# First layer of a four-layer adapted block: contraction pairs over seven banks, and one gather in four parts

**Profiler page.** The page is one execution under the profiler, slowest core; times in us unless marked ns, Lnnn a source line. Parts: engine busy times, 40 slices in busy tenths (PEclk is TensorE's granted clock), DMA queues, the critical chain, the costliest instruction groups (busy, mean ns, idle before and its releaser), DMA issues.

```text
span 247.1 us, 3461 instructions; the slowest of 8 cores (242.2 to 247.1 us)
## 1 busy us (share of the span) xinstructions
PE 231.2 (94%) x1348; PEld 203.5 (82%) x1348; DVE 161.7 (65%) x253; ACT 128.6 (52%) x213; POOL 16.2 (7%) x24
## 2 busy tenths in 40 slices
PE   6587999989999999999999999999999999999970
PEld 5376889878888888988888988889888888888970
DVE  2346896779866687657888657866856665564232
ACT  3436662568755566546777547755743333343010
POOL 7400360000000000000300000000000000000000
PEclk9999999999999999999999999999999999999996
DMA  5999599755865454444596445454653547300004
GB/s 112 210 280 298 199 289 289 307 174 171 261 247 172 170 172 170 170 170 172 164 301 215 172 171 172 170 170 170 194 199 137 204 159 267 121 3 0 0 3 170
DMA packets 8592, 44.43 MB, mean 180 GB/s; under 512 B 1056, under 2 KB 1968, under 8 KB 4224
## 3 DMA queue, kind: packets, MB, share of 16 engines
q1 hardware_dynamic: 7632, 40.37, 48.6%
q0 software_dynamic: 944, 3.84, 5.5%
HBM read 43.16 MB, written 1.05 MB: 179 GB/s over the span
## 4 chain that ended last, share of the span: by engine, by line
PE 78%; DMA 10%; DVE 6%; SPq 2%; ACT 2%; issue 1%; DVEq 0%; ACTq 0%
PE acc L746 73%; DMA raw<-in_weights 10%; PE proj L746 4%; DVE wlo L513 2%; SPq L259 1%; ACT whi L316 1%; DVE res L739 1%; SPq L255 1%; DVE res L611 1%; DVE res L615 0%; DVE bgu_f L522 0%; ACT rows_hi L316 0%; DVE x_both L513 0%; DVEq L109 0%; DVE r_gu L605 0%
## 5 line engine op out<-in xcount | busy, mean ns | idle before, releaser
L746 PE MATMUL acc<-x_both,whi 128*128 128x512 f32 (+1 forms) x424 | 148.1, 391 | 4.8 <-DVE x_both L513 4.8
L746 PE MATMUL acc<-x_both,wlo 128*128 128x256 f32 x408 | 115.6, 283 | 0.0
L513 DVE TENSOR_TENSOR wlo<-raw,whi 128x1024 fp32r<-128x1024 f32 (+2 forms) x76 | 88.7, 1167 | 34.1 <-ACT whi L316 34.1
L746 PEld LDWEIGHTS acc<-x_both,whi 128*128 128x128 f32 x424 | 79.9, 191 | 20.7 <-issue 5.0
L316 ACT ACTIVATE whi<-raw 128x1024 fp32r<-128x1024 f32 (+2 forms) x76 | 76.5, 1007 | 23.9 <-PE acc L746 13.7
L746 PEld LDWEIGHTS acc<-x_both,wlo 128*128 128x128 f32 x408 | 78.6, 193 | 1.3
L746 PE MATMUL acc<-act_both,whi 128*128 128x512 f32 (+1 forms) x189 | 59.9, 373 | 0.0
L746 PE MATMUL acc<-act_both,wlo 128*128 128x256 f32 x168 | 47.2, 281 | 0.0
L746 PEld LDWEIGHTS acc<-act_both,whi 128*128 128x128 f32 x189 | 34.2, 189 | 6.4
L746 PEld LDWEIGHTS acc<-act_both,wlo 128*128 128x128 f32 x168 | 31.8, 189 | 0.1
L316 ACT ACTIVATE x_both<-res 128x256 fp32r<-128x256 f32 (+2 forms) x20 | 9.2, 459 | 36.1 <-DVE res L628 17.1
(11 more groups left out here) (105 smaller groups left out, 128.4 us busy)
## 6 DMA issues: line engine op xcount, KB each, us to landing
raw<-in_weights SPq DMA_DIRECT2D x33, 1024.0 KB, 5.1
raw<-in_weights SPq DMA_DIRECT2D x4, 512.0 KB, 11.1
out_y<-res SPq DMA_DIRECT2D x3, 256.0 KB, 2.5
raw<-in_weights SPq DMA_DIRECT2D x4, 128.0 KB, 3.1
res<-in_x SPq DMA_DIRECT2D x2, 256.0 KB, 5.8
raw<-in_weights SPq DMA_DIRECT2D x2, 256.0 KB, 10.0
raw<-in_last_weights SPq DMA_DIRECT2D x1, 512.0 KB, 3.3
res<-in_x SPq DMA_DIRECT2D x1, 384.0 KB
```

The source lines that it names most:

```text
L513: return nc.vector.tensor_tensor(dst, src, hi.bitcast(F32), ALU.subtract)
L746: return pe.matmul(dst, stationary, moving, start=start, stop=stop)
```

**Starting point.**

| what | before |
|---|---|
| time, median of 3 runs | 247.81 us |
| span of the profiled execution, slowest core | 247.1 us (cores 242.2 to 247.1) |
| TensorE busy | 231.2 us (94%) |
| VectorE busy | 161.7 us (65%) |
| ScalarE busy | 128.6 us (52%) |
| DMA | 44.43 MB, mean 180 GB/s |

**Task.**

```python
# per core: x is 256 tokens x 1024; A*, B* are rank-16 factors picked by the batch's ids
x = x + (x @ W.T + b + 2.0 * (x @ A0[id0]) @ B0[id0])          # first layer
gate = x @ Wg.T + 0.5 * (x @ Ag[id1].T) @ Bg[id1].T            # 2752 wide
up   = x @ Wu.T + 0.5 * (x @ Au[id1].T) @ Bu[id1].T
act  = silu(gate) * up
x = x + (act @ Wd.T + 0.5 * (act @ Ad[id1].T) @ Bd[id1].T)
x = x + ((x @ B2[id2].T) @ A2[id2].T)
x = x + ((x @ B3[id3].T) @ A3[id3].T)
```

**Patch.** The contraction is cut in four pairs q of k tiles. For the pairs 0 to 2 the loops run over the output tiles 0 to 6, each with a bank of its own (`base`: three `acc` and the four `proj` banks); then pair 3 closes each tile in turn, with the rank-16 part, and tile 7 is done whole, last, in `acc[3]`, which `t0` had before it. All blocks of this layer are `thrice`. Weights come as 256-column slices of the same arrays (`W_PARTS` are (pair, first tile, end tile)), x in three parts. The high and low parts of the pairs 2 and 3 lie in `act_both`, which is free then. `t0` comes after pair 1. The gathers of A0 and B0 wait until all parts of pair 0 are split. The gather of `bgu_raw` is cut in four by columns, issued one by one later on. The projections are two matmuls of 256 columns into one accumulator in place of one of 512, so the sums of two halves (`rows_sum`) go away. The first units of the next layer are split in another order among the `x1` steps.

```diff
-EARLY = 3
+EARLY = KH // 2
-X_PARTS = [(0, 1), (1, 3), (3, 5), (5, 8)]
-W_PARTS = [(0, 0, 2), (0, 2, 4), (0, 4, 6), (0, 6, 8), (1, 0, 4), (1, 4, 8), (2, 0, 8), (3, 0, 8)]
+X_PARTS = [(0, 2), (2, 4), (4, 8)]
+PAIR = 2 * P
+LAST = KH - 1
+W_PARTS = [(0, 0, 1), (0, 1, 2), (0, 2, 4), (0, 4, LAST), (1, 0, 4), (1, 4, LAST), (0, LAST, KH),
+           (2, 0, 4), (2, 4, KH), (1, LAST, KH), (3, 0, 4), (3, 4, KH)]
+X_AFTER = {0: 0, 3: 1, 5: 2}
 def split_count(u):
-    if u <= W_PARTS[-1][0]:
-        return sum(w <= u for w, _, _ in W_PARTS)
-    return len(W_PARTS) + u - W_PARTS[-1][0]
+    if u < KH:
+        return 1 + max(n for n, (q, _, _) in enumerate(W_PARTS) if q == u // 2)
+    return len(W_PARTS) + u - KH + 1
-FIRST_ADD = 2
-WARM_UP = 14
+WARM_UP = 18
+T0_AFTER = 1
+A0_AFTER, B0_AFTER = 6, 9
...
+        base = [t[:, 0:TB] for t in acc[0:3] + proj + acc[3:4]]
+        t0, tgu, td, tuv = (t[:, 0:TB] for t in (acc[3], proj[0], proj[2], proj[0]))
...
+            for n, (q, a, b) in enumerate(W_PARTS):
+                if q >= RAWS:
+                    sp.wait_ge(split_done, split_count(2 * (q - RAWS) + 1))
+                for m in range(a, b, 2):
+                    halves = min(b - m, 2)
+                    src = weights[m // 2].rearrange("p (h c) -> p h c", h=2)
+                    sp.dma_start(base_raw(q, m, m + halves).rearrange("p (h c) -> p h c", h=halves),
+                                 src[:, m % 2:m % 2 + halves, q * PAIR:(q + 1) * PAIR]).then_inc(first_in[n], 16)
+                if n in X_AFTER:
+                    load_x(X_AFTER[n])
...
             pool.wait_ge(rows_known, 1)
+            pool.wait_ge(split_done, split_count(1))
             gather(G_A0, a0_raw[:], a0)
             gather(G_B0, b_raw[0:GRP], b0)
+            pool.wait_ge(split_done, split_count(2))
             gather(G_AGU, agu_raw[:], agu)
-            pool.wait_ge(split_done, split_count(4))
-            gather(G_BGU, bgu_raw[:], bgu)
+            pool.wait_ge(split_done, split_count(KH - 1))
+            pool.wait_ge(rows_known, 2)
+            gather_bgu(0)
             gather(G_AD, ad_raw[:], ad)
+            pool.wait_ge(factor_done, F_B0)
+            gather(G_BD, b_raw[:], bd)
+            pool.wait_ge(act_split, 1)
+            gather_bgu(1)
+            pool.wait_ge(act_split, 3)
+            gather_bgu(2)
...
+            pool.wait_ge(act_split, 6)
+            gather_bgu(3)
...
             for n in range(len(W_PARTS)):        # ScalarE; VectorE the same with *_lo
                 first_hi(n)
+                if n in X_AFTER:
+                    first_x_hi(X_AFTER[n])
+                if n == A0_AFTER:
                     a0_hi()
+                if n == B0_AFTER:
+                    b0_hi()
             round_rows(t0, T_0)
+            for m in range(LAST):
                 x1_round(m)
+                if m == 1:
+                    unit_hi(KH)
+            unit_hi(KH + 1)
+            agu_hi()
+            x1_round(LAST)
             bgu_hi(0)
+            unit_hi(KH + 2)
             round_rows(tgu, T_GU)
+            unit_hi(KH + 3)
...
+            for q in range(EARLY - 1):
+                pe.wait_ge(x_split, part_of(X_PARTS, 2 * q + 1) + 1)
+                for m in range(LAST):
+                    base_ready(q, m)
+                    base_block(q, m)
+                if q == T0_AFTER:
                     pe.wait_ge(factor_done, F_A0)
                     pe.wait_ge(zeroed, N_ZEROED)
+                    pe.wait_ge(x_split, len(X_PARTS))
                     for k in range(KH):
                         ins = project(t0, a_first[:, k, :], x_both[:, k], k == 0, k == KH - 1)
                     ins.then_inc(t_full, 1)
+            for m in range(KH):
+                for q in range(EARLY - 1 if m < LAST else 0, EARLY):
+                    base_ready(q, m)
+                    if m == LAST and q == 0:
+                        pe.wait_ge(rows_ready, T_0)
+                    base_block(q, m)
+                if m == 0:
+                    pe.wait_ge(factor_done, F_B0)
+                    pe.wait_ge(rows_ready, T_0)
+                mm(base[m], b_first[:, tile(m)], r0[:], stop=True).then_inc(group_done, 1)
```

More of the change, by code:

```diff
@@ L73, in ring_index @@
 def ring_index(u):
-    return u if u < U_DT else u - 1
+    return u if u < RING else u - (KH - RING) if u < U_DT else u - (KH - RING) - 1
 def group_count(f, up):
@@ L153, in adapted_layers @@
         r_uv = sb("r_uv", [P, TB], F32R)
-        rows_sum = sb("rows_sum", [P, TB], F32)
         rows_hi = sb("rows_hi", [P, TB], F32R)
@@ L164, in adapted_layers @@
         row_of = sb("row_of", [P, N_GATHERS], I32)
+        bgu_rows = sb("bgu_rows", [P, BGU_PARTS], I32)
+        bgu_rule = sb("bgu_rule", [P, 2, BGU_PARTS], I32)
         acc = [ctx.enter_context(nc.psum_tensor(f"acc{i}", [P, 2 * TB], F32)) for i in range(4)]
@@ L167, in adapted_layers @@
         out_bank = acc + [proj[1]]
-        t0, tgu, td = proj[0], proj[1], proj[2]
-        tuv = proj[0][:, 0:TB]
+        base = [t[:, 0:TB] for t in acc[0:3] + proj + acc[3:4]]
+        t0, tgu, td, tuv = (t[:, 0:TB] for t in (acc[3], proj[0], proj[2], proj[0]))
+        act_flat = act_both[:].rearrange("p f s n -> p (f s n)")
+        late_w = act_flat[:, 0:4 * KH * PAIR].rearrange("p (n c) -> p n c", n=4)
+        last_w = act_flat[:, 4 * KH * PAIR:4 * (KH + 1) * PAIR].rearrange("p (n c) -> p n c", n=4)
         fold_low_ps, fold_ps = proj[3][0:GRP - RANK, RANK:2 * RANK], proj[3][0:GRP, 0:RANK]
@@ L175, in adapted_layers @@
         x_in = [sem(f"x_in{k}") for k in range(len(X_PARTS))]
-        first_in = [sem(f"first_in{n}") for n in range(len(W_PARTS) + 2)]
+        first_in = [sem(f"first_in{n}") for n in range(len(W_PARTS))]
         raw_in = [sem(f"raw_in{s}") for s in range(RAWS)]
         scaled_ids = sem("scaled_ids")
+        bgu_ruled = sem("bgu_ruled")
         rows_known = sem("rows_known")
+        gathered_bgu = [sem(f"gathered_bgu{n}") for n in range(BGU_PARTS)]
         gathered = [sem(f"gathered{g}") for g in range(N_GATHERS)]
@@ L190, in adapted_layers @@
         x_split = sem("x_split")
-        x1_part = sem("x1_part")
         x1_done = sem("x1_done")
@@ L199, in adapted_layers @@
         t_full = sem("t_full")
-        t_low = sem("t_low")
-        t_whole = sem("t_whole")
         t_rounded = sem("t_rounded")
@@ L248, in raw_unit, with base_hi_lo, base_raw, unit_hi_lo @@
             return raw[:, (u // 2) % RAWS, (u % 2) * UNIT:(u % 2 + 1) * UNIT]
+        def base_hi_lo(q, a, b):
+            c = slice(a * PAIR, b * PAIR)
+            if q < RING // 2 and a == LAST:
+                return (last_w[:, 2 * q + n, :] for n in range(2))
+            if q < RING // 2:
+                return (t[:, 2 * q:2 * q + 2, :].rearrange("p r n -> p (r n)")[:, c] for t in (whi, wlo))
+            at = 2 * (q - RING // 2)
+            return (late_w[:, at + n, c] for n in range(2))
+        def base_raw(q, a, b):
+            return raw[:, q % RAWS, a * PAIR:b * PAIR]
+        def unit_hi_lo(u):
+            if u == U_DT:
+                return dt_hi[:], dt_lo[:]
+            return whi[:, ring_index(u) % RING, :], wlo[:, ring_index(u) % RING, :]
         @block.sync
@@ L255, in load_x @@
                 sp.dma_start(res[:, k, :], x[:, k, :]).then_inc(x_in[n], 16)
[L257 to L268, removed]
+            for n, (q, a, b) in enumerate(W_PARTS):
[8 more added lines that the diff above has]
+                    load_x(X_AFTER[n])
             for q in range(EARLY, N_LOADS):
                 s = q % RAWS
-                if q >= RAWS:
-                    sp.wait_ge(split_done, split_count(2 * (q - RAWS) + 1))
+                sp.wait_ge(split_done, split_count(2 * (q - RAWS) + 1))
                 if 2 * q + 1 < N_UNITS:
@@ L289, in gather, with gather_bgu @@
                     in_offset=bass.IndirectOffsetOnAxis(ap=row_of[0:rows, g:g + 1], axis=0)).then_inc(gathered[g], 16)
-            pool.dma_start(ids_rule_sb[:], ids_rule).then_inc(ids_in, 16)
+            def gather_bgu(n):
+                pool.indirect_dma_start(
+                    out=bgu_raw[:, n * BGU_COLS:(n + 1) * BGU_COLS], out_offset=None,
+                    in_=bgu.rearrange("r (n c) -> (r n) c", n=BGU_PARTS),
+                    in_offset=bass.IndirectOffsetOnAxis(ap=bgu_rows[:, n:n + 1], axis=0)
+                    ).then_inc(gathered_bgu[n], 16)
             pool.dma_start(bias_mask_sb[:], bias_mask).then_inc(bias_mask_in, 16)
+            nc.gpsimd.memset(bgu_rule[:, 0, :], BGU_PARTS).then_inc(bgu_ruled, 1)
+            for n in range(BGU_PARTS):
+                nc.gpsimd.memset(bgu_rule[:, 1, n:n + 1], n).then_inc(bgu_ruled, 1)
             for t in (a_first[:, :, GRP:P], b_first[:], r_gate[:], r_up[:], bgu_f[:, FULL * P:NF * P], fold_rows[:],
@@ L336, in bgu_hi @@
             def bgu_hi(n):
-                act.wait_ge(gathered[G_BGU], 16)
+                act.wait_ge(gathered_bgu[n], 16)
```

(161 more changed lines are left out.)

3 lines of the change are left out of this document (removed).

**Estimate beforehand.** The prediction took TensorE as full from 25 us and starved before. The first layer ending 1.5 us sooner, at 38.9 us, plus the 0.84 us wait saved gave together 2.3 us: 245.5 us, range 241 to 250.5.

**Outcome.** The edit cost 3.0% of the run time.

The changed kernel is slower: 1.0303 times the time of the kernel before (95% interval 1.0265 to 1.034), about 255.6 to 256.1 us against 248.15. In some executions of these kernels up to half of the cores ran at a lower granted clock (about 0.87 on cores 2 to 5 in the profiled execution of the changed kernel), so the times and ratios measured here leave such executions out, and its trace is read on cores 0, 1, 6 and 7, which span 250.8 to 253.6 us.

What follows compares the result with a forecast made beforehand.

Steps and rivals of the forecast that it cites:

- the path named for the other side: Start and next layer: gather takes 9.4 us again, TensorE idles over 7 us, VectorE delays another 2 us; about 251 us.
- the sum: First layer: A0 lands near 22.1 us, split 22.9, projection done 25.0, then 5.0, 5.9 and 3.0 us; ends at 38.9.
- wait for the projection rows: After the first layer: the 0.84 us wait for rows of the gate and up projections goes away.
- A0 waits until pair 0 is split: Start: gather of A0 waits for pair 0's last slice, behind all of x; 3 MB at about 220 GB/s, near 15.7 us.
- The gather's landing: First layer: the A0 gather takes 6.4 us, as the later gather did, so A0 lands near 22.1 us.
- TensorE has done pairs 0 and 1 near 17 us: First layer: TensorE finishes pairs 0 and 1 near 17 us, then stands in line behind A0.
- The stall at A0: First layer: TensorE waits for A0 once pairs 0 and 1 are done; without it the saving would be about 6 us.
- worst case: Start and next layer: TensorE idles over 7 us at A0, restarts slowly, next layer another 2 us later; about 251 us.
- the 8 matmuls in 8 to 12 us: Start of the old kernel: TensorE starves, holding only 8 matmuls while the DMA engines are 92% busy.
- the order of the splits gives slack: Switch of layers: the unit order gives slack, so the 0.84 us wait goes too.
- Afterwards TensorE has the same columns to do: After the first layer and the projection-row wait: TensorE's columns are unchanged, so all savings must come from those two places.

**Why the prediction was wrong.**

The forecast was 245.5 us with a range of 241 to 250.5, faster; the kernel takes about 256. The outcome was above even the path named for the other side, about 251 us.

**Main cause.** The loss lies foremost in the first layer, at two limits side by side: the gather of A0 is held back until pair 0 is split, with ScalarE and VectorE (which split the operands) in line behind it, and the weights come in pieces of 1 KB. With the gathers of A0 and B0 issued early alone the kernel took 256.3 us, with the weights laid out so that pieces are 1 to 4 KB alone 256.1, with both 251.1: the ratio to the kernel before falls from 1.0303 to 1.0107, 4.9 us, where each edit by itself gave nothing. The first layer then ends at 37.5 us (median), 2.7 us before the old kernel's 40.2; two costs elsewhere outweigh that, 1.9 us at the switch of layers and 2.0 us in the gate/up stage. With all four taken out (early gathers, long pieces, splits of the next layer in another order, and the projection of the hidden activations as one wide matmul) the contraction pairs are a small gain: 246.5 us, 0.9919 (0.9888 to 0.9951) of the kernel before.

**Where the 10.5 us between forecast and result lie.** In medians of cores 0, 1, 6 and 7 of the changed kernel, A0's projection began 4.1 us later than the sum had it (27.0 us, not 22.9). From there to the end of the first layer it took 17.2 us, not 16.0, so 1.2 more. The switch of layers cost 1.9 us and the gate/up stage 2.0, both put at nothing, and the 0.84 us expected from the wait for the projection rows was no gain in the median. These add up to 10.0 us.

**"A0 waits until pair 0 is split": right as a mechanism, wrong in size.** The prediction put the issue of the gather near 15.7 us, from 3 MB at 220 GB/s. It was 20.94 us on core 6. The byte count held: that core had moved 2.96 MB by 15.7 us. But the last part of x had landed only at 17.4 us, with 3.5 MB moved, 1.7 us of the miss. The splits of that part and of the last slice then took until 20.08, and the issue another 0.9; the sum treated landing, split and issue as one moment and so put these 3.5 us at nothing. The gather's landing was overestimated (6.4 us; it was 3.9), which hid part of the miss. A0's projection began at 25.7 to 27.5 us on cores 0, 1, 6 and 7, not at 22.9.

**"TensorE has done pairs 0 and 1 near 17 us": wrong.** It had done them at 22.4 to 23.9 us on these four cores. The stall at A0 was 2.9 to 4.7 us, less than the 5.9 us between 17 and 22.9. This is why taking the wait for A0 away was not enough. The prediction also said that without this stall the gain would be about 6 us; its own terms give 2.3 + 5.9, about 8 us.

**Why each limit hid the other.** With the gathers issued early, their 0.3 MB move among the first loads. The last part of x reached ScalarE at 20.8 us in place of 17.6, and TensorE had done pairs 0 and 1 at 27.0 us in place of 23.1 (medians). With the long pieces alone TensorE had done them at 21.4 us, but then waited 4.5 us for A0 and restarted at half clock. With both it had done them at 21.8 us and went on without a stop. Of the 6.8 us by which the first layer is shorter then (44.3 to 37.5 us), 3.9 are idle time of TensorE (6.1 to 2.3 us, medians, rounded); most of the rest, by an estimate from the same traces, is work that no longer runs at half clock.

**The restart.** TensorE had stood 2.9 to 4.7 us before A0's projection. On core 6, after 3.36 us, the 16 matmuls took 2.17 us at full clock. On cores 0, 1 and 7 they took 0.8 to 1.5 us longer from first to last start, in stretches granted half the clock. With the layout edit alone, after 4.41 us idle on core 0, they took 3.64, and the granted clock fell to half in that stretch. The prediction named a slow restart only for its worst case; the sum had no term for it. By the Trainium skill, "TensorE: Matmul & The Clock Gate", section "HAM oscillation — how this bites in real kernels", a wait for DMA can return TensorE to its low clock, so that the work behind it starts cold; the traces agree on these cores, core 6 of the changed kernel apart.

**The old kernel was misread in one place.** The prediction took the 8 matmuls in 8 to 12 us on core 3 as a lack of data. Its blocks started 0.64 us apart there and 0.35 us apart later, so half pace was part of it.

**The narrow pieces were not priced at all.** From 5 to 25 us the DMA engines moved 3.99 MB with them and 5.08 MB in larger rows on core 0, 4.4 and 5.0 MB in the median of eight cores. Packets of 1024 bytes took 60 and 62 ns on average in 10 to 20 us (cores 0 and 6; median 46), so four take some 240 ns (184 by the median); packets of 4096 bytes took 166 to 177 ns (median 159) in the same stretch with the other layout. The Trainium skill, "DMA: Bandwidth & Descriptors", section "Specifications", puts the smallest transfer for line rate at 512 bytes. Here twice that moved 22 bytes per ns and engine, by the medians, where 4096 bytes moved 26: the measurement decides. And with only three raw buffers the load of pair 3 waits for the split of pair 0's last slice, at 20.1 us on core 6. Pair 3 then came at 29 and 33 us with the early gathers alone, at 24 and 25 us with both edits (core 0).

**The switch of layers.** The sum took it as free, on the ground that the order of the splits gives slack; only the worst case had 2 us for it. It was 1.99 us from the last addition to the first gate/up projection, 0.12 before. VectorE has seven residuals, two unit splits of 1.2 us and the factor ahead of it. With the second unit and the factor moved up among the residuals the gap was 0.12 us on all cores. The time of that edit alone, 1.027 (1.0226 to 1.0313), is not apart from the changed kernel's; together with the wide projection, on top of gather and layout, the ratio went from 1.0107 to 0.9919, intervals apart.

**"Afterwards TensorE has the same columns to do": true, and not enough.** The same columns took 2.0 us longer from the first gate addition to the end of the down layer. With the projection of the hidden activations as two matmuls of 256 columns, a weight block steps at 353 to 354 ns on average; put back as one of 512 columns, at 346 to 347, and the 2.0 us are back in the trace, with everything else as changed. The time of that edit alone, 1.0242 (1.0192 to 1.0293), is not apart from the changed kernel's 1.0303 (1.0265 to 1.034).

**The 0.84 us wait for the projection rows** is on no core of the changed kernel. But before it was 0.44 to 0.86 us on three cores, the slowest among them, 0.11 on one and nothing on four: from the first projection to the first gate addition the median is 10.4 us before and after. The wait of some cores was counted as the whole kernel's.

**What to carry to other kernels.**

When a tiling changes the shape of a load, price the load anew, and give the split and the issue behind the landing terms of their own. A gather that engines wait for in program order belongs early, but its bytes then compete with the first loads: here that alone gave nothing. When one of two parallel limits is lifted without effect, lift both before the theory is dropped. Equal columns are not equal time: compare the step of the blocks before and after.

**What the hardware showed beyond that.**

The step of a weight block (512 and 256 columns in turn) has two steady mean values, 346 to 347 and 353 to 354 ns, with the same instructions, clock and buffers. In the slow one the starts repeat every 1060 ns over three blocks, with single steps of 230 to 241 ns for 512 columns; in the fast one these are 229 to 230 (but 235 once behind an addition). The kernel before was fast from its second hidden tile on; the down layer has 353 ns in both kernels. Three matmuls of 256 columns in a row behind each gate group go with the slow value, and one of 256 with one of 512 with the fast one; that replacing them restores the fast one is shown, why the sequence matters is open.

Landing times of the same 128-row gather of A0 ranged from 3.8 us (changed kernel, core 5) to 11.5 us (early gather with narrow loads, core 4). Its size is the same in all of them, so size does not set the time. Between issue and landing the DMA engines were busy 0.81 of the time in the first case and 0.89 in the second, which is close; what else made the difference stays open.
